# Moving the first layer normalisation of a windowed-attention block from ScalarE to VectorE

### What is the reference?

```python
# x: (16, 128, 128, 128) float32, channels last; 4x4 windows, 4 heads of 32 channels
def _ln_c(v, eps=1e-6):
    m = jnp.mean(v, axis=-1, keepdims=True)
    s = jnp.var(v, axis=-1, keepdims=True)
    return (v - m) / jnp.sqrt(s + eps)
...
x = x + _L0_conv_ref(_ln_c(x), w_qkv, w_proj, b_proj)   # window attention on the normalised x
t = _to_tokens(x)
t = t + _L0_ffn_ref(_ln_t(t), gate_w, gate_b, weight1, weight2)
# _L0_ffn_ref: gate logits over 2048 tokens, softmax over tokens, 8 best tokens of each of
# 64 experts, an expert MLP on the pooled tokens, the result scattered back
```

### Which lines change?

VectorE applies the first normalisation, at once behind the small operation that makes `nmr` (L651), and ahead of `max` or `max_index` where the slot has one. ScalarE's four operations a block go. Sizes, types and buffers stay, and the other engines' code is unchanged: `xn_ready` is now raised by VectorE, and GpSimd and TensorE wait for it as before.

```diff
@@ ScalarE, step
-                    if has(0):
-
-                        i = u % 2
-                        act.wait_ge(nmr_ready, n + 1)
-                        if has(2):
-                            act.wait_ge(x_turned, n - 2 + 1)
-                        for j in range(J):
-                            ins = nc.scalar.activation(xn[i][:, C * j:C * j + C], xin[u % 4][:, C * j:C * j + C],
-                                                       ACT.Identity, bias=nmr[i][:, j:j + 1],
-                                                       scale=rstd[i][:, j:j + 1])
-                        ins.then_inc(xn_ready, 1)
@@ VectorE, step
                         dve.scalar_tensor_tensor(out=nmr[i][:, lo:hi], in0=mean2[i][:, lo:hi], scalar=-0.5,
                                                  in1=rstd[i][:, lo:hi], op0=ALU.mult, op1=ALU.mult)\
                            .then_inc(nmr_ready, 1)
+                    if ln1:
+
+                        dve.wait_ge(nmr_ready, n + 1)
+                        if has(2):
+                            dve.wait_ge(x_turned, n - 2 + 1)
+                        for j in range(J):
+                            ins = dve.tensor_scalar(xn[i][:, C * j:C * j + C], xin[u % 4][:, C * j:C * j + C],
+                                                    rstd[i][:, j:j + 1], nmr[i][:, j:j + 1], ALU.mult, ALU.add)
+                        ins.then_inc(xn_ready, 1)
                     if u == 1 and chunk is not None:
```

### What does the profiler show before the change?

How to read it: one execution, slowest core, us unless ns; L and a number is a source line. 1 busy time by engine, 2 the same in 40 slices (tenths; PEclk the granted TensorE clock), 3 DMA queues, 4 the chain that set the end, 5 groups by cost and what they waited for, 6 DMA issues and landing times. The chain is left out here.

```text
span 4369.3 us, 151039 instructions
## 1 busy us (share of the span) xinstructions
PE 4106.9 (94%) x50637; PEld 2830.9 (65%) x50637; DVE 3606.1 (83%) x11819; ACT 3240.4 (74%) x6546; POOL 3098.4 (71%) x3746
## 2 busy tenths in 40 slices
PE   8999999999999999999999999999999999997172
PEld 5666666666666666666666666666666666664052
DVE  6888888888888888888888888888888888887795
ACT  6788878887888788878887888778877887785030
POOL 6777777777777777777777777777777777775717
PEclk9999999999999999999999999999999999999585
DMA  4545454545554445455445555455455455555161
GB/s 126 136 134 135 135 135 135 135 135 134 135 135 135 134 135 135 135 134 135 134 134 135 135 134 134 134 137 135 135 135 135 134 134 135 135 142 159 39 241 38
DMA packets 372002, 581.90 MB, mean 133 GB/s; under 512 B 88688, under 2 KB 91312, under 8 KB 371952
## 3 DMA queue, kind: packets, MB, share of 16 engines
q1 hardware_dynamic: 366576, 572.43, 48.0%
q0 software_dynamic: 4096, 8.32, 0.7%
q10 hardware_dynamic: 1280, 0.53, 0.0%
HBM read 173.05 MB, written 138.94 MB: 71 GB/s over the span
## 5 line engine op out<-in xcount | busy, mean ns | idle before, releaser
L333 POOL TENSOR_TENSOR rstd<-vareps,minus_half 128x8 f32<-128x8 f32 (+1 forms) x520 | 846.2, 1627 | 729.1 <-DVE vareps L614 729.0
L355 POOL TENSOR_SCALAR tn<-arena_a,rstd,nmr 128x128 f32<-128x128 f32 x2048 | 888.4, 448 | 1.2 <-DVE nmr L651 1.2
L526 ACT ACTIVATE arena_b<-arena_d,nmr,rstd 128x128 f32<-128x128 f32 x2048 | 838.3, 483 | 5.3 <-DVE nmr L651 4.4
L575 DVE TENSOR_REDUCE mx<-bank 128x16 f32<-128x512 f32 x512 | 351.8, 687 | 502.9 <-PE bank L432 502.7
L345 POOL TENSOR_TENSOR arena_c<-arena_c,rc 128x512 f32<-128x512 f32 x512 | 536.7, 1048 | 292.4 <-DVE nmr L651 290.5
L324 POOL TENSOR_TENSOR arena_a<-arena_d,bp_sb 128x512 f32<-128x512 f32 x512 | 651.0, 1272 | 72.7 <-ACT arena_b L526 15.1
L440 PE MATMUL bank<-wp_sb,oT 128*128 128x128 f32 x4096 | 593.1, 288 | 2.1 <-ACT oT L512 2.1
L417 PE MATMUL bank<-w_sb,arena_b 128*128 128x128 f32 x4096 | 592.7, 288 | 0.0
L379 PE MATMUL bank<-arena_b,w_sb 128*128 128x512 f32 x1024 | 577.0, 645 | 0.7 <-ACT arena_b L488 0.7
L417 PEld LDWEIGHTS bank<-w_sb,arena_b 128*128 128x128 f32 x4096 | 496.1, 191 | 103.2 <-issue 103.2
L440 PEld LDWEIGHTS bank<-wp_sb,oT 128*128 128x128 f32 x4096 | 495.5, 191 | 103.9 <-issue 100.9
(11 more groups left out here) (126 smaller groups left out, 6882.0 us busy)
## 6 DMA issues: line engine op xcount, KB each, us to landing
arena_d<-in_x SPq DMA_DIRECT2D x512, 256.0 KB, 3.0
arena_a<-arena_b SPq DMA_DIRECT2D x2048, 64.0 KB, 2.0
arena_b<-arena_c SPq DMA_DIRECT2D x2048, 64.0 KB, 2.0
out<-arena_a SPq DMA_DIRECT2D x512, 256.0 KB, 3.0
w1r<-in_L_ffn_weight SPq DMA_DIRECT2D x64, 256.0 KB, 6.0
w2r<-in_L_ffn_weight SPq DMA_DIRECT2D x64, 256.0 KB, 5.1
arena_a<-out,toku POOLq DMA_INDIRECT x64, 2.6
out<-arena_a,put_u POOLq DMA_INDIRECT x64, 2.3
```

What stands on the lines that cost most here:

```text
L333: pool.tensor_tensor(rstd[i][:, lo:hi], vareps[i][:, lo:hi], minus_half[:, lo:hi], ALU.pow)\
L355: ins = pool.tensor_scalar(tn[k][:, C * j:C * j + C], t[:, C * j:C * j + C], rstd[i][:, 4 + j:5 + j], nmr[i][:, 4 + j:5 + j], ALU.mult, AL ...
L526: ins = nc.scalar.activation(xn[i][:, C * j:C * j + C], xin[u % 4][:, C * j:C * j + C], ACT.Identity, bias=nmr[i][:, j:j + 1], scale=rstd[ ...
```

### How long did it take before?

| | |
|---|---|
| time, median of 3 runs | 4371.38 us |
| span of the profiled execution | 4369.3 us |
| PE busy | 4106.9 us (94%) |
| DVE busy | 3606.1 us (83%) |
| ACT busy | 3240.4 us (74%) |
| POOL busy | 3098.4 us (71%) |
| from 2500 to 3500 us: PE, DVE, ACT, POOL busy | 1000.00, 836.95, 801.33, 730.54 us |
| ACT, the first normalisation (L526), 2048 operations | 838.3 us, 483 ns each |

### What was expected?

TensorE bounds the kernel at 62.3 us a chunk; with the four operations VectorE probably takes over at 63.3 us, 1.0 us longer. Over 64 chunks that adds about 65 us to 4371 us: 4435 us, range 4368 to 4550 us.

### Faster or slower?

Slower: a run takes 8.6% more time than it did.

The changed kernel takes 4750.25 us (4745.35 to 4751.86, four runs) against 4371.51 us: the ratio is 1.0863, with a 95% interval of 1.0847 to 1.0878. The move of the normalisation costs 379 us. The profiled execution spans 4743.6 us, 374 us more than the 4369.3 us before; over the 64 chunks of eight slots that is 5.85 us a chunk.

The account below looks back on a forecast made before the run.

Parts of the forecast that it names:

- What bounds the kernel: Main loop: TensorE sets the pace at 62.3 us a chunk; after the change VectorE, at 62.2 to 63.8, probably does.
- The 53.4 us: VectorE's need per chunk of eight slots before the change: 8 x 6.04 us plus about 5.1 us for two longer slots.
- the size of the four operations: VectorE's four added operations a block: 1.1 to 1.3 us with the wait for nmr, from three taking 0.86 us in the tail.
- GpSimd's power pushed out of place: GpSimd's power ends only about 0.25 us before nmr needs it; GpSimd work starting beside the new operations easily delays it.
- Late starts after the long operations: After max_index VectorE starts its next step some 2.6 us late, about what TensorE's transposes leave it.
- The way out to "no change": Four operations overlap to under 1.09 us, VectorE stays inside TensorE's period, late starts are absorbed: 4371 us; chance of same 0.19.
- ScalarE's relief: The change takes 1.64 us a block from ScalarE, which is not on the path: no real gain; chance of faster 0.03.

### Why was the prediction wrong?

**The main cause.** In the changed kernel one of VectorE's four new operations starts while GpSimd multiplies the probabilities, and stands still until GpSimd is done: it takes 1073 ns where the others take 332 and 336, and the four take 1.84 us where they take 1.11 with GpSimd idle. On average one of the four takes 0.522 us, against 0.343 undisturbed: per chunk of eight slots that is 32 x (0.522 - 0.343) = 5.7 us, and 0.2 us more at a small copy (0.39 us instead of 0.15); the span grew by 5.85 us a chunk. With GpSimd's multiplication halved and VectorE's code unchanged the kernel takes 4525.2 us. With the multiplication cut to one of 16 groups and its addition replaced by a copy on ScalarE, VectorE does the same work and the kernel takes 4383.2 us, against 4750.3 us for the changed kernel and 4372.8 us for the kernel before. The Trainium skill, "SBUF — State Buffer", section "Who interferes with whom", says that VectorE and GpSimd share a pair of ports into SBUF under an exclusive lock, and that the one that comes second is blocked for the whole instruction of the other, where VectorE's runs in a 2-port mode, which `tensor_scalar` and copies can enter, or has two SBUF inputs. The 1073 ns operation that ends with GpSimd's agrees. So does the converse in its direction: with VectorE's four operations made into one, which takes 0.55 us and starts 0.11 us first, GpSimd's multiplication took 1.34 us instead of 1.05.

**What bounds the kernel: right.** The prediction had TensorE at 62.3 us a chunk with VectorE next at 53.4 us, and VectorE taking over. It did: it is busy for 962 of 1000 us and waits for no other engine, and TensorE falls to 914 of 1000. The 53.4 us itself was 1.0 us low. It took every step as 6.04 us; but in the kernel before VectorE waited 62.8 us in 500 for the scores, 7.85 us a chunk, which leaves 54.4 us, 0.6 of them time in which its small sum stood still behind GpSimd's addition.

**The step that failed: the size of the four operations.** The prediction took 1.1 to 1.3 us from three operations of the same kind in the tail, 0.86 us. For an engine left alone that is right: 1.11 us measured in the first slots of the changed kernel. But the tail rows were taken where GpSimd was issuing DMAs, and in the loop GpSimd begins a 1.05 us two-input operation 0.1 us behind the start of these four, released by the same `nmr`. The prediction had no term for that standing still, so these four were too small by 0.5 to 0.7 us a slot, 4 to 6 us a chunk: it had VectorE at 63.3 us a chunk, 1.0 us longer than before, and it needs 68.2. Against an undisturbed 1.11 us the 0.73 us in each of 512 blocks are 374 of the 379 us.

**GpSimd's power pushed out of place: not what happened.** The prediction named work of GpSimd beside the new operations as a danger, but by way of its power reaching `nmr` late. In the changed kernel the power waits for VectorE (117 us in 500), not the other way round. The harm goes straight through VectorE's instructions.

**Late starts after the long operations: small.** The prediction feared the slots with `max` and `max_index`. With GpSimd's multiplication in full size moved behind its second normalisation, and its addition replaced by a copy on ScalarE, no operation is held up: VectorE does the chunk in 62.3 us, those two slots among the eight, and the kernel takes 4378.7 us. So the undisturbed work of the four operations costs 6 to 10 us of 4373, the late starts included. Even that is hardly more than noise: it comes from one execution of each kernel, and the kernel before itself took 4370 to 4381 us.

**The way out to "no change": its condition wasn't met.** It asked for four operations under 1.09 us, and they took 1.84. The price was about right: in the two kernels where nothing held them up they took 1.11 us, and the time was 4379 and 4383 us.

**ScalarE's relief: worth nothing, as said.** With the four operations added to VectorE and ScalarE's kept, the kernel takes 4756.0 us, against 4750.3 with ScalarE's gone.

**A row that told it.** In the kernel before, from 2000 to 2500 us, VectorE's first small sum behind the statistics takes 246 ns and two operations of the same shape right behind it 164 ns each; one of those sums takes 0.76 us, at 2030.16, while GpSimd's addition runs from 2029.62 for 1.27 us:

```profile
L599 DVE TENSOR_TENSOR mean<-raw 128x8 f32<-128x8 f32 x64 | 15.7, 246 | 2.9
...
L602 DVE TENSOR_TENSOR csum<-raw 128x8 f32<-128x8 f32 x64 | 10.5, 164 | 0.0
...
2029.62 1.27 POOL L324 TENSOR_TENSOR arena_a<-arena_d,bp_sb 128x512 f32<-128x512 f32 x1
2030.16 0.76 DVE L599 TENSOR_TENSOR mean<-raw 128x8 f32<-128x8 f32 x1
```

The first two are groups, the other two are from the timeline. A mean above that of its like neighbours was here the mark of an operation that is sometimes held up.

### What carries over to other kernels?

Before an operation is moved to VectorE, read what GpSimd runs at that moment, not only how full VectorE is: beside a two-input GpSimd operation released by the same signal, a short VectorE operation costs up to the whole of GpSimd's. Take its duration from a stretch where GpSimd does what it will do there, or count both. Moving one collision away can make another: it did when the multiplication was moved (4541 us), and when the four operations were made one (4576 us, in part by a wait of 2.75 us a chunk that stays unexplained). The loss was gone only with the addition off GpSimd too, and then the move still gained nothing.

### What did the runs show of the hardware?

- Not every pair collides. Held up beside GpSimd's two-input multiplication or addition were VectorE's `tensor_scalar` (1073 ns instead of about 340), its small copy (1.17 us instead of 0.15), its small sum of two SBUF tensors (up to 1.19 us instead of 0.17) and, once in the first slots, `nmr` (1.00 us, against 0.10 to 0.17). VectorE's `bn_stats`, with one input from SBUF, took 276 to 278 ns in every kernel, also while the addition ran.
- GpSimd's own `tensor_scalar`, one SBUF tensor in and one out, held nothing up: with GpSimd's multiplication moved behind it, it ran beside VectorE's four operations, these took 1.11 us, and one of GpSimd's grew from 448 to 483 ns. By the rule of the Trainium skill named above the later of the two would have waited for the other's whole instruction here; the trace shows no such wait, and the measurement decides.
- One VectorE operation over 128x512 took 0.55 us where nothing held it up, against 1.11 us for four over 128x128.
